# Second sampling's second batch gathered inside the attention of the first batch

## The edit

The second sampling processes only the first batch's 18 tiles and gathers two tiles of the second batch into buffers that outlive it. The attention begins with the first batch alone. The other second-batch tiles are handled in "beats", five to a tile, the first ten in the lead and one in each of the next 80 windows: GpSimd multiplies corners 1 and 2 by their weights, adds corner 2 to 1 and corner 3 to 0, and issues the next gather; ScalarE scales corners 0 and 3; TensorE transposes the two sums of each tap into one PSUM area, which adds them, and applies the tap weights; VectorE copies and adds the results. The second batch's normalisation, projection and values follow in windows 81 to 99. The row turning, sum turning and weighing burst of a window also change place (BURST from 2 to 3). Loads of constants that only early layers need are given back, for room.

```diff
-ROWS_AT = (0, 3, 5, 7)
+ROWS_AT = (2, 4, 6, 8)
-BURST = 2
+BURST, BESIDE = 3, 5
+BEATS = 5
+NORM_AT, PROJ_AT, VALUES_AT, STORE_AT = 81, 85, 91, 10
...
-                for i in range(ALL_TILES):
+                for i in range(TILES + 2 if modulated else ALL_TILES):
...
+                def fetch(j, gr):
+                    pool.wait_ge(s["ab_full"], no.ab["turned", j - 2, gr] + 1)
+                    for k in range(gr * GK, (gr + 1) * GK):
+                        at = (TILES + j) * K2 + k
+                        nc.gpsimd.indirect_dma_start(
+                            corner[:, j % 2, k, :], None, g["table2"],
+                            bass.IndirectOffsetOnAxis(ap=g["idx2"][:, at:at + 1], axis=0),
+                        ).then_inc(landed[j % 2][gr], 16)
+
+                def mix(j, q):
+
+                    if q == 0:
+                        for gr in range(GROUPS):
+                            pool.wait_ge(landed[j % 2][gr], 16 * GK * (j // 2 + 1))
+                        weigh_corner(j, 1)
+                    if 1 <= q <= GROUPS and 2 <= j + 1 < TILES:
+                        fetch(j + 1, q - 1)
+                    if q == 1:
+                        weigh_corner(j, 2)
+                    if q == 2:
+                        chain.link(add_corner(j, 1, 2))
+                    if q == 4:
+                        pool.wait_ge(s["scaled"], j + 1)
+                        add_corner(j, 0, 3).then_inc(s["mixed"], 1)
+
+                for q in range(BEATS):
+                    mix(0, q)
...
+                def scale_corner(j, m):
+
+                    if m >= 2 * K2:
+                        return
+                    k, c = m // 2, (0, 3)[m % 2]
+                    if m % (2 * GK) == 0:
+                        act.wait_ge(landed[j % 2][k // GK], 16 * GK * (j // 2 + 1))
+                    at = corner[:, j % 2, k, c * 128:(c + 1) * 128]
+                    ins = nc.scalar.activation(at, at, ACT.Copy, scale=weight[:, j, k, c:c + 1])
+                    if m == 2 * K2 - 1:
+                        ins.then_inc(s["scaled"], 1)
...
+                def turn_samples(j, gr):
+
+                    pe.wait_ge(s["mixed"], j + 1)
+                    bank = enter_ab(no.ab["turned", j, gr])
+                    for k in range(GK):
+                        for c in range(2):
+                            last = nc.tensor.matmul(ps[:, bank, k * 128:(k + 1) * 128],
+                                                    corner[:, j % 2, gr * GK + k, c * 128:(c + 1) * 128], g["ident"][:, :],
+                                                    start=(k == 0 and c == 0), stop=(k == GK - 1 and c == 1),
+                                                    is_transpose=True)
+                    last.then_inc(s["ab_full"], 1)
...
+                        if j == BURST:
+                            if at in ROWS_AT and gb < BATCHES - 1:
+                                rows((gb + 1) * CT + ROWS_AT.index(at))
+                            if at == TURN_AT and gb:
+                                turn_sums(gb - 1)
+                            if w:
+                                weigh(w - 1)
                         score(w, j)
-                        if w and j == BURST:
-                            weigh(w - 1)
+                        if j == BESIDE:
+                            beat(WARM + w)
+                            if w == NORM_AT + 1:
+                                bank = enter_ab(no.ab["means"])
+                                means(1, ps[:, bank, 0:2]).then_inc(s["ab_full"], 1)
+                            for n in proj_of(w):
+                                proj(n)
+                            for n in values_of(w):
+                                value(n)
```

More of the change, by code:

```diff
@@ L189, in sampling_layer @@
         if modulated:
+            wts, idx = g["wts2"], g["idx2"]
+            third = sb("corner", [128, K2, 4 * 128])
+            corners = [g["corner2"][:, 0, :, :], g["corner2"][:, 1, :, :], third]
             mk = sb("mk", [128, B, TILES * K2])
@@ L198, in sampling_layer @@
         table = [nc.dram_tensor(f"table{2 * modulated}_{b}", [TROWS, 4 * 128], F32).ap() for b in range(B)]
+        if modulated:
+            g["table2"] = table[1]
+        tiles = TILES if modulated else ALL_TILES
         gather = [[s[f"gather{slot}{gr}"] for gr in range(GROUPS)] for slot in range(SLOTS)]
@@ L215, in fetch @@
                         nc.gpsimd.indirect_dma_start(
-                            corner[:, slot, k, :], None, table[b],
+                            corners[slot][:, k, :], None, table[b],
                             bass.IndirectOffsetOnAxis(ap=idx[:, i * K2 + k:i * K2 + k + 1], axis=0),
-                        ).then_inc(gather[slot][gr], 16)
-                for i in range(ALL_TILES):
+                        ).then_inc((gather if i < tiles else g["landed2"])[slot][gr], 16)
+                for i in range(TILES + 2 if modulated else ALL_TILES):
                     if i % TILES == 0:
@@ L304, in take_turned @@
                                    ps[:, 3 * (i % 2):3 * (i % 2) + 3, 0:CH]).then_inc(s["turned"], 1)
-                for i in range(ALL_TILES + 1):
-                    if i < ALL_TILES:
+                for i in range(tiles + 1):
+                    if i < tiles:
                         first_corner(i)
@@ L393, in stats @@
                     nc.vector.bn_stats(g["bst"][:, b, n, :], g["x"][:, i * 128:(i + 1) * 128])
[L395 to L396 removed]
+                for i in range(tiles + LAG2 + 1):
+                    if i < tiles:
                         sum_corners(i)
[L398 removed]
+                    if 0 <= i - LAG2 < tiles:
                         add(i - LAG2)
@@ L701, in __init__ @@
                 self.st["rows", ROWS_WARM.index(n)] = len(self.st)
+            if n % 9 == 8:
+                self.beside(n // 9)
         for w in range(WINDOWS):
             gb, at = divmod(w, WPB)
-            if at == TURN_AT and gb:
-                self.ab["turn", gb - 1] = len(self.ab)
             if gb == BATCHES - 1 and at in Z_AT:
@@ L719, in __init__, with beside, turned_at, proj_of @@
             self.ab["z", c] = len(self.ab)
+    def beside(self, beat):
+        j, q = turned_at(beat)
+        if j < TILES:
+            if q < GROUPS:
+                self.ab["turned", j, q] = len(self.ab)
+            if q == BEATS - 1:
+                self.ab["combined", j] = len(self.ab)
 def max_of(w, j):
     return LEAD + PAIRS * w + j
+def turned_at(beat):
+    return divmod(beat, BEATS)
+def proj_of(w):
+    n = 2 * (w - PROJ_AT)
+    return range(2 * NCH + n, 2 * NCH + n + 2) if 0 <= n < 2 * NCH else ()
+def values_of(w):
+    n = 2 * (w - VALUES_AT)
+    return range(TILES + n, TILES + n + 2) if 0 <= n < TILES else ()
 def attention_layer(nc, g, out):
@@ L860, in _, with weigh_corner @@
                 nc.gpsimd.memset(v_s[:, :, :, HD:HD + 1], 1.0).then_inc(s["const"], 1)
[L861 to L868, removed]
+                def weigh_corner(j, c):
+                    part_c = corner[:, j % 2, :, c * 128:(c + 1) * 128]
+                    chain.link(nc.gpsimd.tensor_tensor(
+                        part_c, part_c, weight[:, j, :, c].unsqueeze(2).to_broadcast([128, K2, 128]), ALU.mult))
@@ new lines, in add_corner @@
+                def add_corner(j, c, d):
+                    to, by = (corner[:, j % 2, :, i * 128:(i + 1) * 128] for i in (c, d))
+                    return nc.gpsimd.tensor_tensor(to, to, by, ALU.add)
+                def fetch(j, gr):
[6 more added lines that the diff above has]
+                        ).then_inc(landed[j % 2][gr], 16)
@@ L869, in _ @@
+                for q in range(BEATS):
+                    mix(0, q)
+                for n in range(HALF):
+                    side, cols = part_of(n)
+                    pool.wait_ge(s["part2"], 2 * n + 2)
+                    nc.gpsimd.tensor_tensor(part[:, side, 2, cols], rest[:, n % 2, :], part[:, side, 1, cols],
+                                            ALU.subtract).then_inc(s["split"], 1)
                 pool.wait_ge(s["const"], 1)
@@ L888, in _, with beat @@
+                def beat(at):
+                    j, q = turned_at(at)
+                    if j + 1 < TILES:
+                        mix(j + 1, q)
+                for n in range(LEAD):
+                    if n % 9 == 0:
+                        beat(n // 9)
+                    if n % WPC == WPC - 1:
+                        split_max(n // WPC)
+                pool.wait_ge(s["st_free"], no.st["value", TILES - 1] + 1)
                 take_v(0)
                 take_v(1)
-                split_max(CT)
@@ L891, in _ @@
[L891 to L900, removed]
+                for w in range(WINDOWS):
+                    gb, at = divmod(w, WPB)
+                    if at == 0 and gb:
+                        for n in range(2, NH):
+                            if last_batch(n - 2) == gb - 1:
+                                if n == HEADS:
```

(132 more changed lines are left out.)

151 lines of the change are left out of this document (95 added, 56 removed).

## The computation

```python
# second sampling: for each of 9 taps, 4 corners with weights and a mask
sampled = (wy0*wx0)*g(y0, x0) + (wy0*wx1)*g(y0, x0+1) + (wy1*wx0)*g(y0+1, x0) + (wy1*wx1)*g(y0+1, x0+1)
out = einsum('bckhw,ock->bohw', sampled * mask, w_dc) + b_dc
# attention: 8 heads of 16, 2304 positions, per batch
q, k, v = proj(Wq), proj(Wk), proj(Wv)
attn = softmax(q k^T / 4);  z = (attn v) Wo
```

## The kernel as it stood

| | |
|---|---|
| median of 3 runs | 2412.55 us (2412.36 to 2413.9) |
| profiled execution, its own time | 2411.24 us |
| its span in the profile | 2409.4 us |
| second sampling, gather and after | 878.8 to 1305.3 us |
| attention: first normalisation step | 1307.8 us |
| attention: projection steps (24) | 1313.6 to 1345.0 us |
| attention: lead of maxima | 1345.0 to about 1388 us |
| 1700 to 2000 us, busy of 300: PE / DVE / ACT / POOL | 294.4 / 254.2 / 225.6 / 24.3 us |
| 1000 to 1050 us, busy of 50: PE / DVE / ACT / POOL | 24.6 / 37.0 / 16.8 / 38.1 us |
| granted TensorE clock, 1000 to 1050 us, 1700 to 2000 us | 0.64, 1.00 of full |

### Its profile

One profiled execution on the slowest core, in us unless ns is written; L12 is line 12 of the kernel. 1 busy time (PEld: TensorE's weight loads), 2 busy tenths in 40 slices (PEclk: granted clock), 3 DMA queues, 4 the chain that ended last, 5 costly groups with the idle time before them and its releaser, 6 DMA issues. The chain is left out here.

```text
span 2409.4 us, 36129 instructions
## 1 busy us (share of the span) xinstructions
PE 1808.8 (75%) x12040; PEld 1012.6 (42%) x12040; DVE 1867.1 (77%) x4774; ACT 1115.1 (46%) x2728; POOL 974.2 (40%) x1186
## 2 busy tenths in 40 slices
PE   3344444488888854444445899999999999999998
PEld 2344444435454524444444444444444444444433
DVE  3777777689999847777776988888888888888871
ACT  2333333210000023333333377777777777777776
POOL 2777777546666637777775300000000000000000
PEclk8666666689999976667666899999999999999999
DMA  8877777400000087677673400000000000000001
GB/s 246 258 207 206 207 208 209 136 1 1 1 1 1 1 254 212 205 206 207 207 206 102 161 13 21 26 21 26 21 21 26 21 26 21 20 27 14 25 1 40
DMA packets 112986, 229.69 MB, mean 95 GB/s; under 512 B 18976, under 2 KB 64160, under 8 KB 112544
## 3 DMA queue, kind: packets, MB, share of 16 engines
q0 software_dynamic: 51840, 169.91, 23.7%
q1 hardware_dynamic: 60960, 57.47, 8.1%
HBM read 195.86 MB, written 31.46 MB: 94 GB/s over the span
## 5 line engine op out<-in xcount | busy, mean ns | idle before, releaser
L999 DVE TENSOR_REDUCE l_mx<-ps 128x1 f32<-128x384 f32 x1728 | 832.5, 549 | 144.5 <-PE ps L1093 144.0
L933 ACT ACTIVATE l_e<-ps 128x384 f32<-128x384 f32 x1728 | 700.6, 508 | 249.5 <-PE ps L1079 245.8
L375 DVE SCALAR_TENSOR_TENSOR l_samp<-l_corner,l_wts,l_samp 128x128 f32<-128x128 f32 x1944 | 568.8, 349 | 224.1 <-ACT l_samp L295 208.7
L215 POOL DMA_INDIRECT l_corner<-table,l_idx x648 | 628.1, 969 | 270.2 <-issue 194.6
L1093 PE MATMUL ps<-l_ka,l_qs 96*128 96x384 bf16 x1728 | 577.5, 336 | 4.8 <-DVE l_part L991 2.2
L1079 PE MATMUL ps<-l_qs,l_ks 99*128 99x384 bf16 x1728 | 564.9, 330 | 11.8 <-ACT l_qs L938 6.5
L458 PE MATMUL ps<-c_ident,l_samp 128*128 128x128 f32 x648 | 155.7, 424 | 471.0 <-DVE l_samp L375 471.0
L295 ACT ACTIVATE l_samp<-l_corner,l_wts 128x128 f32<-128x128 f32 x648 | 212.7, 391 | 547.5 <-DMA l_corner<-table,l_idx 541.1
L880 POOL CAST l_nsp<-l_nm 128x3 bf16<-128x3 f32 x96 | 18.1, 188 | 897.0 <-DVE l_nm L1004 897.0
L604 DVE SCALAR_TENSOR_TENSOR l_prod<-ps,c_b,l_pad 128x384 f32<-128x384 f32 x588 | 312.3, 609 | 25.3 <-PE ps L639 25.3
L458 PEld LDWEIGHTS ps<-c_ident,l_samp 128*128 128x128 f32 x648 | 127.0, 222 | 485.6 <-DVE l_samp L375 444.3
(11 more groups left out here) (118 smaller groups left out, 1062.8 us busy)
## 6 DMA issues: line engine op xcount, KB each, us to landing
table<-l_tok SPq DMA_DIRECT2D x32, 640.0 KB, 8.0
l_corner<-table,l_idx POOLq DMA_INDIRECT x648, 3.6
qk_parts<-l_part SPq DMA_DIRECT2D x12, 576.0 KB, 5.0
l_ka<-qk_parts SPq DMA_DIRECT2D x96, 72.0 KB, 2.4
l_ks<-qk_parts SPq DMA_DIRECT2D x96, 72.0 KB, 2.4
l_qs<-qk_parts SPq DMA_DIRECT2D x96, 48.0 KB, 2.0
x_map<-in_x SPq DMA_DIRECT2D x2, 1152.0 KB, 6.5
l_qs<-qk_parts SPq DMA_DIRECT2D x96, 24.0 KB, 1.7
```

Of the source, the lines that this page charges most:

```text
L215: nc.gpsimd.indirect_dma_start(corner[:, slot, k, :], None, table[b], bass.IndirectOffsetOnAxis(ap=idx[:, i * K2 + k:i * K2 + k + 1], axis=0),
L375: last = nc.vector.scalar_tensor_tensor(samp[:, slot, k, :], corner[:, slot, k, j * 128:(j + 1) * 128], wts[:, w:w + 1], samp[:, slot, k, ...
L933: nc.scalar.activation(e[:, w % 2, i, :], ps[:, st_bank(at), 0:QC], ACT.Exp).then_inc(s["st_free"], 1)
L999: nc.vector.tensor_reduce(mx[:, ga % 2, u // NQC, u % NQC:u % NQC + 1], ps[:, ab_bank(at), 0:CH], AX.X, ALU.max) \
```

## On the chip

New time over old: 0.9533, so faster.

The changed kernel takes 2298.69 us (median of 8 runs, 2297.35 to 2300.15) against 2411.47 us, a ratio of 0.9533 (95% interval 0.9522 to 0.9543): 112.8 us less. The forecast was 85 us less.

What follows compares the result with a forecast made beforehand. GpSimd's gather was taken to bound the second sampling, and TensorE, 98% busy, the attention windows. The terms -197 - 16 + 6 + 97 + 15 + 10 gave -85 us, so 2327 us, between 2300 and 2362 us.

Steps and rivals of the forecast that it cites:

- The gather's end: Second sampling: GpSimd left with 180 of 324 transfers at 1.28 us, issuing ends near 1109 us, attention starts 197 us earlier.
- The order inside a window: Attention windows: the prediction has no term for the changed place of turned rows and burst.
- 98% busy: TensorE through the attention windows: 98% busy, so work moved there is paid in full.
- The rest of the sum: Whole kernel: the priced terms, -197 - 16 + 6 + 97 + 15 + 10 = -85 us.
- The moved work paid in full on TensorE: TensorE: 18 tiles of 5.4 us, 97 us; projections and values 15 us; extra waits 10 us; 111 us in the windows.
- The lead: First row maximum to first weighing burst: 11 us longer, for two of the 18 tiles.
- The two rates set side by side: Beat windows: ScalarE's 40 exponentials and 18 scalings take 22 us, below the about 28 us of five windows.
- The scaling's price: ScalarE in the beats: 18 scalings per tile at 0.33 us each.
- The head of the attention: Attention's head: 12 of 24 projection steps go (16 us), GpSimd's weighing of one tile adds 6 us; 10 us shorter.
- The strongest way to the other side: Beat windows: GpSimd needs 34 us a tile, 16 tiles stretch 6 us each, 2423 us; slower overall has chance 0.04.
- The range: Whole kernel: time between 2300 and 2362 us, likeliest 2327 us.

## Review

### Why the prediction had the right direction and too small a gain

The main cause of the outcome: 16 tiles' gathers no longer stand alone on the path. The attention starts at 1115.6 instead of 1307.8 us, 192.2 us earlier, and with the new window order on both sides the moved work takes about 119 us of that back: 2298.7 us against 2372.2 us with the new order alone, 73.5 us less. That order inside a window gives another 39.3 us by itself (2411.5 to 2372.2 us). Together that is the 112.8 us.

**The gather's end, forecast 197 us earlier, measured 192.2.** Right to 5 us. GpSimd's issuing ended at 1107.9 us, as counted from 1.28 us a transfer, but the layer was left only 7.7 us later, while I had counted about 2. The last transfer landed at 1110.5 us; what fills the 4.9 us behind it stays open.

**The order inside a window, counted as nothing.** This is the step that failed. The change list said that the turned rows and the burst change place, and no term was written for it. Put into the kernel before alone, it cut nine windows from 41.85 to 40.2 us and the kernel by 39.3 us; with the old order put back, the changed kernel took 28.7 us more. Most of it was a wait of 0.28 us ahead of the turned rows at a window's end, four times in nine windows (a product started 0.44 us after the one ahead of it instead of 0.17). TensorE, "98% busy", left room for that: over nine windows 0.77 us of idle time and as much again inside the modelled ends of its matmuls. The prediction read the 98% only as "what is added is paid in full", and not what could be gained.

**The rest of the sum, right by luck.** With the old order put back the kernel, which then has only what the prediction priced, took 2327.4 us; the forecast was 2327. Its terms were not that good: the gather gave 5 us less than forecast and the head 17 us less, and the windows cost about 21 us less (90 us against 111), which cancels.

**The moved work paid in full on TensorE, forecast 111 us in the windows.** With the new order on both sides the windows grew from 962.7 to 1062.6 us, 100 us. The breakdown was further off than the total. A tile was forecast at 5.4 us of TensorE, from busy times that include the tail of a group; in a row of six the transposes take 0.65 us, 0.11 us each instead of 0.165, and nine products 2.01 us, 0.22 us instead of 0.27, so a tile is 4.0 us. The 81 windows with beats cost 74 us above the run without beats (438.1 against 364.1 us), 16 tiles of 4.0 us are 64 us. Waits for ScalarE are in the difference: leaving out 17 of its 18 scalings per tile gave 16.8 us, leaving out half of the transposes 4.5 us instead of 18. Both engines take turns as the pace, and the transposes are not paid in full; no run left out both together. Moreover, 18 windows with the second batch's normalisation, 12 projections and 18 values cost 23 us where 15 were forecast: the nine with the normalisation and projections 17.6 us instead of 10, the nine with the values 5.6 us instead of 5. What the 7.6 us too many in the first nine are made of, no run took apart; their chain of waits (1658 to 1716 us) runs for 11.5% of the time through ScalarE's copies of the projections (L1077 and L1078), 6.6 us that the forecast did not have.

The lead came out as forecast, 10.4 us longer against 11, but not for the forecast's reason: TensorE was busy for 15.1 us with the two tiles there, partly at the lower of its two clock levels.

**The two rates set side by side, ScalarE 22 of 28 us per tile and so no limit.** The sum was right, ScalarE was busy 82% (40.1 of 49.2 us), and the conclusion wrong. With three banks between the engines, an average of 82% did not take ScalarE off the path: it waited 0.5 to 0.9 us behind a burst of 1.43 us, and in part of the time between bursts it was the one waited for. That more banks would change this, no run tried. The scaling's price was read well: 391 ns alone before, 417 ns among the exponentials, busy 0.42 us each.

The Trainium skill, page "ScalarE: Activation LUTs", section "What ACT_TABLE_LOAD costs", gives an activation 186 ns and 0.833 ns per element, and 93 ns more for each operand that is a column in memory, as the scale is here. The traces agree: 506 ns by that for an exponential of 384 elements, 503 to 512 measured; 386 ns for a scaling of 128, 391 measured. By the same figures 279 of the 386 ns, over two thirds of a scaling of 128 elements, would be fixed cost, an estimate. No run tried longer scalings.

**The head of the attention, forecast 10 us shorter (12 projection steps less, 16 us; GpSimd's weighing of one tile, 6 us more), measured 6.7 us longer.** The weighing ahead of the projections was near its 6 us: without GpSimd's products and sums the first burst came 7.5 us earlier. The 12 projection steps taken away were the mistake. In the kernel before, they covered the way of the first batch's queries and keys through memory; SyncE's transfers in that kernel's timeline, against a first row maximum at 1345.0 us:

```profile
1324.22 8.98 SPq L810 DMA_DIRECT2D qk_parts<-l_part  x6
1337.14 2.64 SPq L823 DMA_DIRECT2D l_qs<-qk_parts  x6
1339.82 2.73 SPq L816 DMA_DIRECT2D l_ka<-qk_parts  x6
```

In the changed kernel the chain of waits runs through them, with TensorE idle; pieces in order of time (start us, us):

```profile
1145.59 0.92 POOL l_part L952
...
1146.89 0.43 SPq L859
1147.37 4.67 DMA qk_parts<-l_part
1152.06 0.32 SPq L872
...
1157.05 2.28 DMA l_ka<-qk_parts
1159.33 0.14 issue
1159.47 0.48 PE ps L1304
```

From the last split at 1146.5 us to the first maximum 13 us pass. In the kernel before, the same way took 13 us too, from 1331.5 us (the second three of the transfers at L810) to the last landing at 1344.4 us, 0.6 us ahead of the first maximum: it ran under the second batch's 12 projection steps. So taking those steps away gave 0.6 us instead of 16. That is read from these two traces; no run put other work there.

**The strongest way to the other side: GpSimd falls behind and the time is 2423 us.** It did not occur. With GpSimd's products left out the 81 windows stayed at 437.9 us against 438.1. A product took 2.13 us and a sum 2.63 us where 2.6 us were assumed for both, and GpSimd was busy for 34.7 us of a stretch of 49.2.

**The range.** The measured time lies 1.3 us below the lower end, 2300 us. The order inside a window, uncounted, moved it out: with the old order put back the time was 2327.4 us, where the forecast stood.

### What to carry to other kernels

Write a term for every part of a change, also for the one that only moves instructions: windows in which the profile called TensorE 98% busy became 4% shorter. Before counting work that is taken away as a saving, look what ran under it. Between engines joined by a ring of a few banks, compare the stretches between two bursts, not the averages of a tile: an engine busy for 82% set part of the pace here. And a total that fits is no proof of its terms: here errors of 5, 17 and 21 us cancelled.

### What the runs showed of the hardware

A float32 transpose of 128 x 128 lasts 272 ns in its row (39.3 us over 288 as busy time, 0.136 each), but behind six in a row the next product starts after 0.65 us, 0.11 us each:

```profile
1244.48 0.82 PE L1373 MATMUL ps<-c_ident,corner 128*128 128x128 f32 x6
1245.13 0.33 PE L1304 MATMUL ps<-l_ka,l_qs 96*128 96x384 bf16 x1
```

The Trainium skill, page "TensorE: Matmul & The Clock Gate", section "Part 4: PE-mode transpose", gives about 275 ns for one of 128 x 128 within a kernel (beside a figure for bf16; these are float32); the 272 ns agree, and are no price for a row of them. The same section says that transposes do not raise the clock; no run here shows a long stretch of transposes alone. Mixed among the windows' products the granted clock stayed at 1.00.

In the lead TensorE had the lower of its two levels (1.2 GHz) while it multiplied the tap weights; the nine products (18 instructions) took 4.20 us there and 2.01 us in the windows, at the higher level. The row of the lead (stretch, length, then busy us of PE, PEld, DVE, ACT, POOL with instructions, granted clock, DMA share, GB/s):

```profile
1183.80:1188.00 4.20, 4.18 (x19) 4.08 (x20) 1.27 (x3) 0.00 (x0) 3.97 (x7) 0.50 0.32 103
```
